# Layer-norm roots on GpSimd, causal mask in row halves, and an earlier projection in a two-layer transformer kernel

### What is the reference?

```python
xn = (x - mean(x)) / sqrt(var(x) + 1e-5)
# first layer: 16 heads of 8
Q, K, V = relu(xn @ Wq + bq), relu(xn @ Wk + bk), relu(xn @ Wv + bv)
scores = Q K^T / sqrt(8), masked by keys and by tril
s = softmax(scores) V + xn
s = gamma * (s - mean(s)) / sqrt(var(s) + 1e-8) + beta
x = x + s * silu(low_precision_ffn(xn))
xn = (x - mean(x)) / sqrt(var(x) + 1e-5)
# second layer: 16 heads of 64, causal softmax, then w_o
y = softmax(causal(q k^T / 8)) v @ w_o
x = x + y * silu(top2_of_8_experts(xn))
```

### What does the change do?

Three things change. In the first attention the Newton rounds of both norms go from VectorE to GpSimd; each root is twelve operations there, with one more to halve the variance, and VectorE keeps the seed and waits for the root before it normalises. The last sequence's rounds stay on VectorE. The mask matmuls, which contracted over all 128 rows, contract over 64 rows in two parts, one row half of TensorE for each bank half; copies of the identity and of the mask, laid out for this, are made by eight transfers in the first norm. In the score rounds each part writes the 64 columns that it reaches, in the maxima rounds the first part writes 128 and the second 64. In the second attention the second projection of a step, with its two split parts, stands ahead of the third score round and no longer behind it. The diff, without the passing of arguments and the new semaphores:

```diff
...
@@ -132,6 +132,12 @@
                 for g in range(N):
                     at = i * T + g * TG
                     sp.dma_start(X[i][:, grp(g), :], x_v[:, at:at + TG, :]).then_inc(loaded[2 * i + g // 2], 16)
+            for whole, halves in ((identb, ident_halves), (far, far_halves)):
+                for h in range(2):
+                    for s in range(2):
+                        half, of = (slice(n * P // 2, (n + 1) * P // 2) for n in (h, s))
+                        sp.dma_start(halves[half, s, :], whole[of, :]).then_inc(halved, 16)
+            sp.wait_ge(halved, 16 * 8)
         @block.scalar
         def _(a):
@@ -626,20 +632,25 @@
     rsqrt_seed_and_newton(v, step, y, t, out[:, :, 1], rounds)
-def add_far(pe, bank, ats, lhsT, rhs):
-    if len(ats) == 1:
-        return pe.matmul(bank[:, ats[0]:ats[0] + P], lhsT[:], rhs[:], start=False, stop=True)
-    apart = (ats[1] - ats[0]) // P
-    blocks = bank[:, ats[0]:ats[1] + P].rearrange("p (n k) -> p n k", k=P)[:, 0:apart + 1:apart]
-    return pe.matmul(blocks, lhsT[:], rhs[:].unsqueeze(1).to_broadcast([P, 2, P]), start=False, stop=True)
-def attention0(nc, NB, XN, G, KM, ident, identb, far, x, Wq, bq, Wk, bk, Wv, bv, gamma, beta, x1_d, mask_d, qs_d, ks_d, w_qkv, given, weights_in):
+def add_far(pe, banks, ats, lhsT, rhs, columns):
+    H = P // 2
+    for s, (lo, hi) in enumerate(columns):
+        for half in range(2):
+            rows = slice(H * half, H * half + H)
+            if len(ats) == 1:
+                into, moving = banks[:, half, ats[0] + lo:ats[0] + hi], rhs[rows, s, lo:hi]
+            else:
+                apart = (ats[1] - ats[0]) // P
+                into = banks[:, half, ats[0]:ats[1] + P].rearrange("p (n k) -> p n k", k=P)[:, 0:apart + 1:apart, lo:hi]
+                moving = rhs[rows, s, lo:hi].unsqueeze(1).to_broadcast([H, 2, hi - lo])
+            last = pe.matmul(into, lhsT[rows, s, :], moving, start=False, stop=s == 1)
+    return last
+def attention0(nc, NB, XN, G, KM, ident, identb, ident_halves, far_halves, x, Wq, bq, Wk, bk, Wv, bv, gamma, beta, x1_d, mask_d, qs_d, ks_d, w_qkv, given, weights_in):
     HEADS, DH, UH = 16, 8, 8
     NT = NB * TB
     SCALE = DH ** -0.5
...
@@ -683,6 +694,7 @@
         stats = sb("stats", [P, TB, 6])
         mv = sb("mv", [P, TB, 2])
         y4, t4 = sb("y4", [P, TB]), sb("t4", [P, TB])
+        half_less, fixed = sb("half_less", [P, TB]), sb("fixed", [P, 2, TB])
         banks = [ps(f"pair_banks{i}", [P, 2, TOK]) for i in range(3)]
         score_bank, max_bank = [banks[2 * k % 3] for k in range(NS)], [banks[(2 * m + 1) % 3] for m in range(NM)]
         pO = ps("pO", [P, TOK])
...
@@ -868,6 +882,9 @@
             for t in V:
                 g.memset(t[:], 1.0).then_inc(v_set, 1)
             g.memset(one[:], 1.0).then_inc(v_set, 1)
+            for n, value in enumerate((-0.5, 1.5)):
+                g.memset(fixed[:, n], value).then_inc(fixed_set, 1)
+            g.wait_ge(fixed_set, 2)
             g.wait_ge(w_in, 16 * loads)
             for w, into in ((wq0, wq), (wk0, wk)):
                 for half in range(2):
@@ -892,6 +909,16 @@
                 step.then(g.tensor_tensor(A[:], A[:], Xs[:], ALU.add))
                 g.sem_inc(x1_made.sem, 1)
+            def newton(step, b, ready, done):
+                ready.wait(g, b)
+                step.then(g.tensor_tensor(half_less[:], mv[:, :, 1], fixed[:, 0], ALU.mult))
+                for _ in range(3):
+                    step.then(g.tensor_tensor(t4[:], y4[:], y4[:], ALU.mult))
+                    step.then(g.tensor_tensor(t4[:], t4[:], half_less[:], ALU.mult))
+                    step.then(g.tensor_tensor(t4[:], t4[:], fixed[:, 1], ALU.add))
+                    step.then(g.tensor_tensor(y4[:], y4[:], t4[:], ALU.mult))
+                g.sem_inc(done.sem, 1)
             step = Steps(g, pool)
             for b in range(2):
                 split(step, b, 0, q_in, q_parts)
@@ -903,7 +930,7 @@
                 step = Steps(g, pool, i, PER_G)
                 step.base = step.base + before
                 if not first:
-                    step.base = step.base - 4
+                    step.base = step.base - FIRST_LESS_G
                 for s in range(4):
                     n = Unit(i, s, first, last)
                     if n.odd and not n.no_before:
@@ -911,6 +938,10 @@
                     if n.prepare:
                         split(step, n.b + 2, 0, q_in, q_parts)
                         split(step, n.b + 2, 1, k_in, k_parts)
+                    if n.odd and not (first and s == 1):
+                        newton(step, n.b - 1, x1_seeded, x1_rooted)
+                    if not n.odd and not n.no_before:
+                        newton(step, n.b - 1, seeded, rooted)
                 if first or last:
                     tail[0] = step
             turns(g, COUNT, turn)
@@ -1059,13 +1090,15 @@
                 step.then(last)
                 step.then(v.tensor_tensor(mv[:, :, 1], mv[:, :, 1], t4[:], ALU.add))
-            def seed(step):
-                step.then(v.tensor_scalar(y4[:].bitcast(I32), mv[:, :, 1].bitcast(I32), -0.5, RSQRT_SEED, ALU.mult, ALU.add))
-            def newton(step):
-                step.then(v.scalar_tensor_tensor(t4[:], y4[:], -0.5, y4[:], ALU.mult, ALU.mult))
-                step.then(v.tensor_tensor(t4[:], t4[:], mv[:, :, 1], ALU.mult))
-                step.then(v.scalar_tensor_tensor(y4[:], t4[:], 1.5, y4[:], ALU.add, ALU.mult))
+            def seed(did):
+                v.tensor_scalar(y4[:].bitcast(I32), mv[:, :, 1].bitcast(I32), -0.5, RSQRT_SEED, ALU.mult, ALU.add).then_inc(did.sem, 1)
+            def newton(step, ready, b):
+                ready.wait(v, b)
+                for _ in range(3):
+                    step.then(v.scalar_tensor_tensor(t4[:], y4[:], -0.5, y4[:], ALU.mult, ALU.mult))
+                    step.then(v.tensor_tensor(t4[:], t4[:], mv[:, :, 1], ALU.mult))
+                    step.then(v.scalar_tensor_tensor(y4[:], t4[:], 1.5, y4[:], ALU.add, ALU.mult))
             def normalise(step, b, parity, piece):
                 A = ATT[parity]
@@ -1077,9 +1110,7 @@
                 elif piece == 2:
                     variance(step)
                 elif piece == 3:
-                    seed(step)
-                elif piece < 7:
-                    newton(step)
+                    seed(seeded)
                 else:
                     for t in range(TB):
                         last = v.tensor_scalar(A[:, t], A[:, t], mv[:, t, 0:1], y4[:, t:t + 1], ALU.subtract, ALU.mult)
@@ -1093,9 +1124,7 @@
                 elif piece == 1:
                     variance(step)
                 elif piece == 2:
-                    seed(step)
-                elif piece < 6:
-                    newton(step)
+                    seed(x1_seeded)
                 else:
                     v.wait_ge(staged, 16 * (b + 1))
                     for t in range(TB):
@@ -1144,18 +1173,15 @@
                     if not n.start:
                         o_normal(step, 2 * u - 2, before_a[0], before_a[1], 0, before_a[2])
                     lead(0, 1)
-                    if n.odd:
-                        norm(5)
-                    else:
-                        norm_x1(5)
                     lead(0, 2)
-                    if n.odd:
-                        norm(6)
-                    else:
-                        norm_x1(6)
+                    if not n.odd and not (first and s <= 2):
+                        x1_rooted.wait(v, b - 2)
+                        v.sem_inc(roots_seen, 1)
+                        norm_x1(3)
                     lead(1, 0)
-                    if n.odd:
-                        norm(7)
+                    if n.odd and not n.no_before:
+                        rooted.wait(v, b - 1)
+                        norm(4)
                     lead(1, 1)
                     lead(1, 2)
                     if not n.end:
@@ -1175,14 +1201,12 @@
                         norm(1)
                     lead(3, 0)
                     if n.odd:
-                        norm_x1(2, 3)
+                        norm_x1(2)
                     else:
                         norm(2)
                     lead(3, 1)
-                    if n.odd:
-                        norm_x1(4)
-                    else:
-                        norm(3, 4)
+                    if not n.odd:
+                        norm(3)
                     lead(3, 2)
                 counts[(first, last)] = step
                 assert first or last or step.n == PER_D, step.n
@@ -1191,12 +1215,16 @@
             step = counts[(COUNT == 1, True)]
             o_normal(step, 2 * NU - 2, NB - 1, 1, 0, 1)
             o_normal(step, 2 * NU - 1, NB - 1, 1, 1, 1)
-            for piece in (5, 6):
-                normalise_x1(step, NB - 2, 0, piece)
-            for piece in range(8):
+            x1_rooted.wait(v, NB - 2)
+            normalise_x1(step, NB - 2, 0, 3)
+            for piece in range(4):
```

(36 more changed lines are left out.)

### What does the profiler show before the change?

One profiled execution on the slowest core, in us unless ns is written; L12 is line 12 of the kernel. 1 busy time (PEld: TensorE's weight loads), 2 busy tenths in 40 slices (PEclk: granted clock), 3 DMA queues, 4 the chain that ended last, 5 costly groups with the idle time before them and its releaser, 6 DMA issues. The chain is left out here.

```text
span 3055.8 us, 58530 instructions
## 1 busy us (share of the span) xinstructions
PE 2446.4 (80%) x19217; PEld 1519.8 (50%) x19231; DVE 2158.4 (71%) x5288; ACT 1467.8 (48%) x2463; POOL 1580.9 (52%) x1686
## 2 busy tenths in 40 slices
PE   0015549998989999669999999967887999999996
PEld 0013313333333333546666666647885666666664
DVE  8988736888878888356666666635564777877774
ACT  3444515555555555135545454535664554545453
POOL 4546530313222221027777777754443777777775
PEclk9997758999999999579999999989998999999998
DMA  2030022223231321201111111132231222222222
GB/s 55 0 129 0 0 90 66 85 80 96 70 103 63 110 64 55 83 18 46 42 48 38 48 41 49 34 89 72 80 85 30 63 56 68 54 68 54 62 55 60
DMA packets 199580, 184.23 MB, mean 60 GB/s; under 512 B 36096, under 2 KB 163137, under 8 KB 199362
## 3 DMA queue, kind: packets, MB, share of 16 engines
q1 hardware_dynamic: 191184, 164.85, 18.8%
q0 software_dynamic: 8192, 16.79, 1.9%
HBM read 105.65 MB, written 69.60 MB: 57 GB/s over the span
## 5 line engine op out<-in xcount | busy, mean ns | idle before, releaser
L1893 DVE CUSTOM_DVE_ANT_0 a_scored<-a_pMax,a_causal 128x128 bf16<-128x128 f32 (+3 forms) x1024 | 450.6, 486 | 369.4 <-PE a_pMax L2048 368.2
L1021 DVE TENSOR_REDUCE a_max<-a_pair_banks 128x2 f32<-128x1024 f32 (+3 forms) x512 | 406.8, 822 | 162.9 <-PE a_pair_banks L636 102.1
L1804 ACT ACTIVATE a_PT<-a_pST 128x1024 f32<-128x1024 f32 (+1 forms) x384 | 338.6, 882 | 350.7 <-PE a_pST L2038 335.0
L955 ACT ACTIVATE a_PT<-a_pair_banks 128x1024 f32<-128x1024 f32 (+1 forms) x384 | 336.7, 883 | 329.0 <-PE a_pair_banks L636 191.5
L1729 POOL TENSOR_SCALAR_AFFINE_SELECT a_PT<-a_PT 128x256 f32<-128x256 f32 x512 | 203.7, 410 | 276.7 <-ACT a_PT L1804 250.1
L889 POOL TENSOR_TENSOR a_att<-a_att,a_rows 128x512 f32<-128x512 f32 x16 | 20.3, 1267 | 560.3 <-DVE a_att L1085 560.3
L2056 PE MATMUL a_pO<-a_PT,a_V 128*64 128x512 f32 (+3 forms) x2048 | 303.9, 439 | 3.5 <-POOL a_PT L1729 3.5
L2031 PE MATMUL a_pST<-a_q_high,a_k_high 64*128 64x512 f32 (+3 forms) x1024 | 199.2, 386 | 54.3 <-ACT a_PT L1804 53.0
L1747 POOL TENSOR_TENSOR a_SM<-a_PT 128x768 f32<-128x768 f32 x128 | 234.9, 1836 | 10.7
L2056 PEld LDWEIGHTS a_pO<-a_PT,a_V 128*64 128x64 f32 x2048 | 135.3, 136 | 157.5 <-issue 119.3
L2048 PE MATMUL a_pMax<-a_k_high,a_q_high 64*128 64x128 f32 (+3 forms) x1024 | 165.2, 359 | 34.4 <-DVE a_max L1893 31.6
(11 more groups left out here) (330 smaller groups left out, 6463.9 us busy)
## 6 DMA issues: line engine op xcount, KB each, us to landing
a_rden<-inverse_sums_dram SPq DMA_DIRECT2D x128, 256.0 KB
a_KS<-k_parts_dram SPq DMA_DIRECT2D x64, 224.0 KB
a_QS<-q_parts_dram SPq DMA_DIRECT2D x64, 192.0 KB
m_x<-x_sorted_dram SPq DMA_DIRECT2D x71, 128.0 KB, 2.2
y_sorted_dram<-m_y SPq DMA_DIRECT2D x71, 128.0 KB, 1.8
x_sorted_dram<-ffn_zeros SPq DMA_DIRECT2D x17, 512.0 KB, 5.1
q_parts_dram<-a_parts SPq DMA_DIRECT2D x16, 384.0 KB, 2.6
k_parts_dram<-a_parts SPq DMA_DIRECT2D x16, 384.0 KB
```

Of the source, the lines that this page charges most:

```text
L955: a.activation(PT[p][:, :, at:at + w], score_bank[k][:, :, 0:w], ACT.Exp, scale=SCALE).then_inc(exped.sem, 1)
L1021: last = v.tensor_reduce(MX[:, :, p, j], max_bank[m][:, :, at:at + (j + 1) * P], AX.X, ALU.max, negate=True)
L1804: a.activation(PT[s.q % 2][:, :, k * TOK:k * TOK + w], pST[:, :, 0:w], ACT.Exp, scale=SCALE).then_inc(exped.sem, 1)
L1893: last = v.tensor_tensor_reduce(scored[:, cc, at:at + w], pMax[:, cc, at:at + w], causal[:, TOK - w:], -1.0, 3e38, ALU.add, ALU.min, MX[pa ...
```

### What were the times without the change?

| what | value |
|---|---|
| median of 3 runs | 3068.52 us (3060.05 to 3068.95) |
| profiled execution, its own time | 3057.6 us |
| its span | 3055.8 us, 58530 instructions |
| TensorE busy | 2446.4 us (80%) x19217 |
| VectorE busy | 2158.4 us (71%) x5288 |
| ScalarE busy | 1467.8 us (48%) x2463 |
| GpSimd busy | 1580.9 us (52%) x1686 |

### What happened to the run time?

New time over old: 0.974, so faster.

The changed kernel takes 2985.88 us (median of 8 runs, 2980.06 to 2993.68) and the kernel before, beside it, 3067.7 us (3055.23 to 3072.23). The ratio is 0.974, with a 95% interval of 0.9723 to 0.9757: 2.6% or about 80 us faster. The profiled execution took 2974.14 us, its span is 2972.4 us.

What follows compares the result with a forecast made beforehand. The prediction took TensorE and VectorE together to bind the first attention and TensorE the second. Its sum was 3068.5 - 60 (first attention) - 38 (second attention) = 2970 us, with a range of 2910 to 3030 us.

Steps and rivals of the forecast that it cites:

- The sum: Whole kernel: 60 us off the first attention and 38 us off the second, from 3068.5 to 2970 us.
- The second attention: Ahead of its third score round, the moved projection fills the wait for exponentials: 38 of 53.0 us gained.
- The masks: First attention: 64-row tiles remove the tile change, 0.1 us on each of 768 mask calls, 77 us of TensorE.
- dependent waits: First attention: they eat part of the 65 to 77 us that both engines lose, leaving about 60 us.
- The roots: First attention: Newton rounds of 32 norms leave VectorE, taken as binding with TensorE, 65 us; almost no new wait.
- The first attention as a whole: Relief of both binding engines, less dependent waits, ends this stage about 60 us sooner.
- The rival: First attention: unhidden mask loads add 0.1 us to 768 calls, roots come late; about 3125 us, chance of slower 0.06.

### Why was the prediction right, and which of its steps were wrong?

**The sum.** 2970 us was predicted, with 2910 to 3030 us as the range; 2985.88 us was measured. A gain of 98 us was forecast and about 80 us came. The main cause of the measured gain is the second projection of each step in the second attention, which now stands ahead of the third score round: alone it makes the kernel 46 us faster. The mask halves alone make it 25 us faster. The roots on GpSimd alone change nothing (ratio 1.0006). These add up to about 70 us; the rest up to 80 us is no larger than the uncertainty of the three. The total came nearer than its two terms, which missed to opposite sides: 60 us were put on the first attention and 31 us shorter it is in the profile, 38 us on the second and it is 51 us shorter (45 us with the move alone). That they partly cancelled is luck.

**The second attention: right, and worth more than predicted.** The prediction took 38 of the 53 us that TensorE waits for exponentials ahead of score matmuls. The mechanism is shown: a matmul stood at the third score round, behind the first projection, 43 times for 43.2 us in sum before, and 12 times for 11.0 us with the projection moved alone. The wait that the prediction counted fell from 53.0 to 22.7 us with the move alone (22.2 us in the changed kernel), so by this measure 30 us and not 38; but the waits of the weight loads ahead of the same matmuls fell too (33.6 to 11.0 us in 400 us). The whole idle time of TensorE's matmuls gives the better size: from 1500 to 1900 us they were busy for 381.39 us before and for 393.09 us after, 11.7 us more of 400. Its score matmuls run from 1346.2 to 3028.5 us with 300.7 us between its two parts, so the parts last about 1380 us; 11.7 of 400 us make 40 us of them, as an estimate, and measured are 46 us with the move alone. A little of the wait is left at the same place: with the move alone, the weight load ahead of a third score round still waited 0.37 us for the second exponential (at 1610.61 us).

**The masks: about right as a relief of TensorE, too large as time.** The prediction put 0.1 us on each of 768 mask calls, for the change between 64-row and 128-row tiles and for halves that run side by side. Where nothing waits and the clock is full, a run of maxima, mask, scores and mask of 256 columns takes 0.37 us where it took 0.87 us, so each mask saves 0.25 us. Over the whole kernel TensorE's busy time fell by 97 us with the masks alone (2446.4 to 2349.1 us in the page), or 0.13 us for each of the 768 masks, with the lower clock in it; 77 us were predicted. But only 25 us of it became time (18 to 32). The prediction took 17 us off for dependent waits, and this is the step that was too small: with the masks alone TensorE's waits for VectorE's maxima rose from 34.0 to 67.1 us in 600 us of the stage, and those for the stacked loads from 0.3 to 15.7 us. The Trainium skill, "TensorE: Matmul & The Clock Gate", The mechanism, says that a weight load is pulled ahead of matmuls in flight when its row group does not conflict or when it goes to the background weight buffer. The trace shows the pulling ahead: the mask's loads start 0.01 us behind the start of the matmuls ahead of them, instead of 0.21 us. It does not fit the first of the two conditions, since these loads and the matmuls in flight both cover both row halves; whether the second is at work, no run here shows.

**The roots: the step that they free a binding engine was wrong.** The prediction said that TensorE and VectorE bind the first attention together, from busy times of 183.35 and 164.14 of 200 us, and counted 65 us of VectorE's time as nearly all inside the loop. With the roots alone moved, VectorE's busy time in the stretch fell to 151.23 us and the kernel took 3069.85 us beside 3066.36 us. VectorE did less and waited more for TensorE. TensorE's waits for VectorE's maxima did fall, from 34.0 to 19.0 us in 600 us, but its waits for the stacked loads rose from 0.3 to 10.7 us in their place. So TensorE was the nearer bound, and a second one stood right behind it; what the roots alone would give without the loads' wait was not tried. Right was that GpSimd's steps are no new wait for VectorE: a root's twelve dependent operations and the halving take 3.6 us there (0.28 us from start to start), for 2.0 us on VectorE, and in the loop VectorE never waits for them. Whether the roots are worth something once the masks have freed TensorE is not shown: the stage is 738.4 us long with the masks alone and 726.5 us with the whole change, but these 12 us are no more than profiles of one kernel can differ by.

**The first attention as a whole: a wait was missing from the sum.** "The stage should end about 60 us sooner", said the prediction, with what dependent waits eat already taken off. The stage ended 31 us sooner. It did not name the wait that took most of the rest: q and k of each sequence are split, stored to DRAM, loaded back as stacked parts, and only then can the maxima matmuls of that sequence begin. Before, TensorE waited 0.3 us for these loads in 600 us of the stage (2.1 us in a second profile of the same code); in the changed kernel it waited 24.6 us. With the stores and loads of sequences 2 to 15 left out, so that only the transfers and their waits go, the changed kernel took 2944.31 us (ratio 0.9629 for 0.974), 34 us less, and the kernel before took the same as ever (0.9995). Without that round trip the stage is 696.9 us long, 60.5 us shorter than before (a difference of two profiles, which 12 us can be off). So about half of what the stage could gain was given back at a wait that the slower loop had hidden. That 60.5 us is also the forecast's size is in part luck: the masks alone took 97 us off TensorE's busy time where 77 us were counted, and the roots, counted as a second relief of about that size, gave nothing alone.

**What holds the round trip up is not one engine.** My first account, GpSimd's work between the normalised output and the stores, fell: with 2.5 us of it left out for each sequence the kernel kept its ratio (0.9746) and TensorE's waits for the loads (27.7 us), because, at the sequence looked at, the q stores then waited in SyncE's queue behind the loads of the maxima's rows. How long the loads take to land is in the chain as well: SyncE issued the stacked loads from 886.64 to 892.89 us, and TensorE went on at 896.82 us. Which order in SyncE's queue, or which other queue, would free the 34 us was not tried.

**The rival.** The way to a slower kernel was that twice as many small matmuls and loads cost 0.1 us more for each mask, and that the roots come late; neither happened. The loads of a mask do take longer in sum (0.21 us for four, where two took 0.11 us), but they run beside the matmuls ahead of them. The matmuls behind a maxima mask start 0.05 us after the mask's start (889.27 to 889.32), for 0.21 us with the old pair (915.29 to 915.50).

### What carries over to other kernels?

Busy shares of 92% and 82% do not mean that two engines bind together: take the load off one alone, and if nothing comes, look which wait took the place of the one that went. Before a gain is counted in a loop whose data go out to DRAM and come back, look how much slack that round trip has, since the wait that a faster loop uncovers can stand near zero in the trace before (0.3 us here, then 24.6 us). A small matmul with another tile shape than its neighbours cost about 0.1 us more here than its columns, and an independent matmul belongs in the hole in front of a dependent one; in this kernel the first was worth 25 us and the second 46 us, and the removal of 65 us from an engine that was second nothing by itself.

### What did the runs show of the hardware that was not expected?

- A short VectorE operation can wait within its own duration for GpSimd. The same cast of 128x32 took 0.18 us at 947.38 and 1.20 us at 919.35, and the second ended with (0.03 us behind) the GpSimd operation that had begun 0.11 us before it:

```profile
919.24 1.28 POOL L908 TENSOR_TENSOR a_att<-a_att,gate 128x512 f32<-128x512 f32 x1 [0.19 <-POOL a_att L907]
919.35 1.20 DVE L1061 CAST a_mparts<-a_mrest 128x32 bf16<-128x32 f32 x1
...
947.38 0.18 DVE L1061 CAST a_mparts<-a_mrest 128x32 bf16<-128x32 f32 x1
```

  The Trainium skill, "SBUF — State Buffer", SBUF: two separate sides, says that a pair of ports is shared between GpSimd and those VectorE operations that use it (in a 2-port mode, or with two inputs in SBUF), that whichever starts first holds it for its whole instruction, and that the other blocks. The trace agrees, if the cast is such an operation, which no run here shows. GpSimd's 0.20 us root steps did not add to it: the cast's mean from 480 to 1200 us was 0.66 us after and 0.70 us before.
- Less work for TensorE came with a lower granted clock. From 500 to 1100 us it was 0.96 before, 0.92 in the changed kernel, 0.90 with the masks alone and 0.94 without the round trip. These are means of stretches that change between the levels of 2.4 and 1.2 GHz. Behind a wait of 3.39 us a pair of 512 columns took 0.61 us (at 933.87 us), and at 889.52 us, without a wait, 0.38 us; the granted clock was 0.50 from 933 to 937 us and 1.00 from 889 to 890 us. So part of what the masks free goes back as slower matmuls; how much was not separated.
- Every four units TensorE pauses by about 3 us at the turn of its loop (838.38, 933.87 and 1029.23 us in the changed kernel), and it did so before, too. No run changed this, and its cause stays open.
